# Both rotary products in one VectorE instruction, and a new order of calls, banks and waits in a pipelined attention and feed-forward kernel

**Trace summary.** The page is one execution under the profiler, slowest core; times in us unless marked ns, Lnnn a source line. Parts: engine busy times, 40 slices in busy tenths (PEclk is TensorE's granted clock), DMA queues, the critical chain, the costliest instruction groups (busy, mean ns, idle before and its releaser), DMA issues.

```text
span 483.4 us, 19864 instructions; the slowest of 8 cores (475.8 to 483.4 us)
## 1 busy us (share of the span) xinstructions
PE 432.5 (89%) x8206; PEld 359.4 (74%) x8230; DVE 388.3 (80%) x859; ACT 338.6 (70%) x607; POOL 322.0 (67%) x204
## 2 busy tenths in 40 slices
PE   4475899989999999999989999989999989999974
PEld 4254688868788877878868888878887788887763
DVE  3668788987898998998987899889899879894434
ACT  2343568857878777787877787877878767777653
POOL 3867686694786696796786688769669638553100
PEclk9998989999999999999999999999999989999997
DMA  7704133243142233134244224313322311311200
GB/s 152 189 16 105 43 100 80 64 116 89 47 123 79 68 112 109 40 90 123 51 85 113 67 59 122 99 43 106 90 68 71 89 41 41 78 37 37 66 1 22
DMA packets 32328, 37.84 MB, mean 78 GB/s; under 512 B 5232, under 2 KB 23024, under 8 KB 32240
## 3 DMA queue, kind: packets, MB, share of 16 engines
q1 hardware_dynamic: 32240, 36.58, 29.5%
HBM read 18.21 MB, written 0.26 MB: 38 GB/s over the span
## 4 chain that ended last, share of the span: by engine, by line
PE 81%; issue 7%; ACT 4%; DVE 4%; POOL 2%; DMA 1%; SPq 1%; ACTq 0%; DVEq 0%; POOLq 0%
PE ring L1082 44%; PE pj L1082 14%; PE sc L1082 9%; PE ring L1115 7%; PE ring L1154 5%; DMA qsc_sb<-qsc_dram 1%; PE ring L1225 1%; DVE norm_v L827 1%; ACT sq L575 1%; ACT qT L580 1%; ACT kT L580 1%; SPq L340 1%; DVE t L325 1%; POOL t L496 0%; POOL t L505 0%
## 5 line engine op out<-in xcount | busy, mean ns | idle before, releaser
L505 POOL TENSOR_TENSOR t<-t,norm_r 128x1024 f32<-128x1024 f32 x48 | 90.5, 1906 | 101.7 <-DVE norm_r L798 101.7
L496 POOL TENSOR_TENSOR t<-t 128x1024 f32<-128x1024 f32 x48 | 112.6, 2367 | 3.4 <-DVE t L325 3.3
L815 DVE TENSOR_TENSOR t<-pj,rot 128x512 f32<-128x512 f32 x96 | 66.1, 688 | 21.9 <-ACT sq L575 18.9
L575 ACT ACTIVATE sq<-pj 128x512 f32<-128x512 f32 x96 | 57.4, 598 | 34.3 <-PE pj L1082 34.0
L1082 PEld LDWEIGHTS ring<-pT,v 64*64 64x64 f32 x2304 | 52.6, 135 | 18.5 <-issue 16.5
L325 DVE TENSOR_TENSOR t<-pj,rot 128x512 f32<-128x512 f32 x96 | 65.3, 680 | 0.0
L1082 PE MATMUL ring<-pT,v 64*64 64x32 f32 x2304 | 61.1, 222 | 3.5 <-issue 3.4
L1082 PE MATMUL pj<-w_hi,xs_hi 128*128 128x512 f32 x96 | 47.1, 490 | 16.2 <-DVE xs_lo L955 13.2
L827 DVE TENSOR_REDUCE norm_v<-sq 128x32 f32<-128x2048 f32 x24 | 54.6, 2276 | 0.0
L515 POOL TENSOR_TENSOR pn<-e,den 128x1024 f32<-128x1024 f32 x24 | 45.8, 1908 | 12.8 <-DVE den L891 12.8
L1082 PE MATMUL ring<-pT,v_sb 64*64 64x32 f32 x768 | 51.8, 220 | 0.3 <-issue 0.2
(11 more groups left out here) (119 smaller groups left out, 954.8 us busy)
## 6 DMA issues: line engine op xcount, KB each, us to landing
v<-v_sb SPq DMA_DIRECT2D x96, 128.0 KB, 2.3
wst<-wqkv_dram SPq DMA_DIRECT2D x66, 128.0 KB, 2.7
v<-v_sb SPq DMA_DIRECT2D x84, 64.0 KB, 2.0
wo_sb<-wo_dram SPq DMA_DIRECT2D x24, 128.0 KB, 2.8
wf_sb<-wf_dram SPq DMA_DIRECT2D x18, 134.5 KB, 2.3
wf_sb<-wf_dram SPq DMA_DIRECT2D x6, 134.0 KB, 2.8
qsc_sb<-qsc_dram SPq DMA_DIRECT2D x6, 128.0 KB, 4.8
v<-wqkv_dram SPq DMA_DIRECT2D x6, 128.0 KB, 4.0
```

Of the source, the lines that this page charges most:

```text
L496: nc.gpsimd.tensor_tensor(v, v, t2[:, g, :], ALU.add).then_inc(joined.sem, 1)
L505: nc.gpsimd.tensor_tensor(v, v, norm_r[:, n % NORMS, g * H:g * H + H].unsqueeze(2).to_broadcast([P, H, D]), ALU.mult).then_inc(normed.sem, 1)
L575: nc.scalar.activation(sq[:, c // 2, h:h + 512], pj[c % 2][:], ACT.Square).then_inc(squared.sem, 1)
L815: nc.vector.tensor_tensor(t1[:, n % 2, g, h:h + 512].rearrange("p (h d) -> p h d", h=heads), bank[:].rearrange("p (h d) -> p h d", h=heads ...
```

**Timings so far.**

| what | value |
|---|---|
| median of 2 runs | 484.7 us (483.8 to 485.59) |
| the profiled execution | 485.15 us, span of its slowest core 483.4 us |
| spans of the 8 cores | 475.8 to 483.4 us |
| busy TensorE (matmul) / weight load | 432.5 us (89%) / 359.4 us (74%) |
| busy VectorE / ScalarE / GpSimd | 388.3 us (80%) / 338.6 us (70%) / 322.0 us (67%) |
| chain that ended last | PE 81%, issue 7%, ACT 4%, DVE 4%, POOL 2% |

**Task.**

```python
def rotate_half(x):
    x1, x2 = jnp.split(x, 2, -1)
    return jnp.concatenate([-x2, x1], -1)

def attn_layer(x, Wqkv, qs, ksc, Wo):       # 16 heads of 64, window 32
    q, k, v = split heads of x @ Wqkv
    q = l2norm(q) * qs
    k = l2norm(k) * ksc
    q = q * cos * scale + rotate_half(q) * sin * scale
    k = k * cos * inv + rotate_half(k) * sin * inv
    return local_attention(q, k, v) @ Wo    # each block of 32 sees itself and the one before

def ffn_layer(x, g, bln, W1, b1, W2, b2):
    a, gate = jnp.split((layernorm(x) * g + bln) @ W1 + b1, 2, -1)
    return a * gelu(gate) @ W2 + b2

for i in range(6):
    x = attn_layer(shift_tokens(x), ...) + x
    x = ffn_layer(shift_tokens(x), ...) + x
# the whole: x + causal_attention(xn) * silu(six layers of xn)
```

**Modification.**

- The cosine product and the sine product of 512 columns become one instruction of 2 x 512 columns. The sine product is stored in its place instead of turned by half a head, so its table is turned on the host, and GpSimd's `join` reads it turned.
- Waits that another wait of the same engine already covers are left out, and several waits stand in another order. The one wait for both halves of queries and keys ahead of the mask's product becomes one wait for each half at the products that read it.
- The calls of a slot stand in a new order on TensorE, VectorE, ScalarE and the DMA queue's engine; the jobs of the ring are ordered likewise and nearly all change their bank. The last query transposes, the key transposes and the variance of a step move from the slot after to the end of the slot, the last products of the causal attention come a slot earlier, and the loop has one slot less.

```diff
-DRAIN = 7
+DRAIN = 6
...
 BANKS = 4
-BANK = {"Q": (0, 2,),
-        "K": (0, 1,),
-        "PT": (0, 2,),
-        "V": (1, 3,),
+BANK = {"Q": (1, 3,),
+        "K": (2, 1,),
+        "PT": (2, 0,),
+        "V": (1, 0,),
         "GATE": (1,),
         "VALUE": (2,),
         "OUT": (2,),
-        "U": (0, 3,),
+        "U": (3, 0,),
         "A_QKV": (2,),
-        "A_SCORES": (3,),
-        "A_PT": (3,),
+        "A_SCORES": (0,),
+        "A_PT": (1,),
         "A_MIX": (2,),
-        "A_OUT": (0,),
-        "MEAN": (1,),
-        "VAR": (2,),
-        "SPREAD": (1,),
-        "ATTN": (1,)}
+        "A_OUT": (1,),
+        "MEAN": (0,),
+        "VAR": (3,),
+        "SPREAD": (3,),
+        "ATTN": (3,)}
 
 JOBS = []
 for s in SLOTS:
-    JOBS += [("Q", s - 2, 1),
-             ("K", s - 2, 0),
-             ("K", s - 2, 1),
-             ("A_OUT", s - 4, 0),
-             ("VAR", s - 4, 0),
-             ("A_SCORES", s - 1, 0),
-             ("A_MIX", s - 2, 0),
-             ("SPREAD", s - 4, 0),
+    JOBS += [("SPREAD", s - 4, 0),
              ("PT", s - 3, 0),
              ("PT", s - 3, 1),
              ("GATE", s - 4, 0),
+             ("VALUE", s - 4, 0),
              ("U", s - 3, 0),
              ("U", s - 3, 1),
-             ("VALUE", s - 4, 0),
              ("V", s - 2, 0),
+             ("A_OUT", s - 3, 0),
              ("OUT", s - 4, 0),
              ("ATTN", s - 3, 0),
              ("V", s - 2, 1),
              ("A_QKV", s, 0),
+             ("Q", s - 1, 0),
+             ("Q", s - 1, 1),
              ("MEAN", s - 3, 0),
-             ("Q", s - 1, 0),
-             ("A_PT", s - 1, 0)]
+             ("A_PT", s - 1, 0),
+             ("K", s - 1, 0),
+             ("VAR", s - 3, 0),
+             ("A_SCORES", s, 0),
+             ("K", s - 1, 1),
+             ("A_MIX", s - 1, 0)]
...
-        sq, t1, t2 = sb("sq", [P, 2, HD]), sb("t1", [P, 2, 2, HD]), sb("t2", [P, 2, HD])
+        sq, t12 = sb("sq", [P, 2, HD]), sb("t12", [P, 3, 2, HD])
+        t1, t2 = t12[:, 0:2], t12[:, 2]
...
-        def turned_product(engine, n, g, h, src):
-
-            heads = 512 // D
-            sines = rot[:, n // NT % 2, 1, n % NT, g, :].rearrange("p (s d) -> p s d", s=2)
-            return engine.tensor_tensor(t2[:, g, h:h + 512].rearrange("p (h s d) -> p h s d", h=heads, s=2),
-                                        src.rearrange("p (h s d) -> p h s d", h=heads, s=2)[:, :, ::-1, :],
-                                        sines.unsqueeze(1).to_broadcast([P, heads, 2, D // 2]), ALU.mult)
...
             for s in SLOTS:
                 load_pieces(s + 4, 3)
+                duplicate_values(s + 4, 1)
                 load_pieces(s + 5, 0)
-                duplicate_values(s + 4, 1)
                 load_pieces(s + 5, 1)
-                duplicate_values(s + 5, 0)
                 load_pieces(s + 5, 2)
+                duplicate_values(s + 4, 0)
...
-                v = t1[:, n % 2, g, :]
-                nc.gpsimd.tensor_tensor(v, v, t2[:, g, :], ALU.add).then_inc(joined.sem, 1)
+                v = t1[:, n % 2, g, :].rearrange("p (h s d) -> p h s d", h=H, s=2)
+                turned = t2[:, g, :].rearrange("p (h s d) -> p h s d", h=H, s=2)[:, :, ::-1, :]
+                nc.gpsimd.tensor_tensor(v, v, turned, ALU.add).then_inc(joined.sem, 1)
 
             def normalise(n, g):
                 if not valid(n):
                     return
 
-                pool.wait_ge(norms_made.sem, norms_made.of(n, CHAIN))
                 pool.wait_ge(joined.sem, joined.of(n, g + 1))
+                if g == 0:
+                    pool.wait_ge(norms_made.sem, norms_made.of(n, CHAIN))
...
                 job, c = ("K", n, j), W + P * (n % NT)
-                if n:
-
+                act.wait_ge(ring_filled, filled(job))
+                if n and j == 0:
                     act.wait_ge(scored.sem, scored.of(n - 1, 1))
-                evacuate(job, kT[:, 4 * j:4 * j + 4, c:c + P], quad(job), k_ready)
+                nc.scalar.activation(kT[:, 4 * j:4 * j + 4, c:c + P], quad(job), ACT.Copy).then_inc(k_ready.sem, 1)
...
+                causal_exp(s - 1)
+                probabilities_out(s - 3, 0)
+                probabilities_out(s - 3, 1)
+                gelu(s - 4, 0)
+                gelu(s - 4, 1)
                 gelu(s - 4, 2)
                 warm_exp(s - 3)
-                values_copy(s - 2, 0)
+                next_weights_high(s - 1)
                 values_out(s - 3, 0)
                 values_out(s - 3, 1)
+                first_weights_high(s, 1)
+                values_copy(s - 2, 0)
                 input_high(s)
                 exponentials(s - 2)
-                first_weights_high(s, 1)
                 square(s, 0)
                 values_copy(s - 2, 1)
+                causal_qkv(s)
                 first_weights_high(s, 2)
-                causal_qkv(s)
                 square(s, 1)
                 queries(s - 1, 0)
                 queries(s - 1, 1)
                 centred_squares(s - 3)
+                keys(s - 1, 0)
+                causal_pT(s - 1)
                 square(s, 2)
-                causal_pT(s - 1)
-                keys(s - 1, 0)
                 keys(s - 1, 1)
                 square(s, 3)
                 causal_mixed(s - 1)
-                causal_exp(s)
-                next_weights_high(s - 1)
-                probabilities_out(s - 2, 0)
-                probabilities_out(s - 2, 1)
-                gelu(s - 3, 0)
-                gelu(s - 3, 1)
                 first_weights_high(s, 3)
...
+                dve.wait_ge(squared.sem, squared.of(n, c + 1))
                 if c == 0:
                     dve.wait_ge(rot_ready.sem, rot_ready.of(n, 1))
                 if c % 2 == 0 and n >= 2:
                     dve.wait_ge(ring_filled, filled(("QK"[g], n - 2, 1)))
                 if c % 2 == 0 and n >= 1:
                     dve.wait_ge(joined.sem, joined.of(n - 1, g + 1))
-                dve.wait_ge(squared.sem, squared.of(n, c + 1))
-                tab = rot[:, n // NT % 2, :, n % NT, g, :]
-                bank, heads = pj[c % 2], H // 2
-                nc.vector.tensor_tensor(t1[:, n % 2, g, h:h + 512].rearrange("p (h d) -> p h d", h=heads),
-                                               bank[:].rearrange("p (h d) -> p h d", h=heads),
-                                               tab[:, 0].unsqueeze(1).to_broadcast([P, heads, D]), ALU.mult)
-                turned_product(nc.vector, n, g, h, bank[:]).then_inc(roped.sem, 1)
+                bank, heads = pj[c % 2], 512 // D
+                both = [P, 2, heads, D]
+                nc.vector.tensor_tensor(t12[:, n % 2:3:2 - n % 2, g, h:h + 512].rearrange("p k (h d) -> p k h d", h=heads),
+                                        bank[:].rearrange("p (h d) -> p h d", h=heads).unsqueeze(1).to_broadcast(both),
+                                        rot[:, n // NT % 2, :, n % NT, g, :].unsqueeze(2).to_broadcast(both),
+                                        ALU.mult).then_inc(roped.sem, 1)
...
-                standardise(s - 2)
-                causal_bias(s + 1)
-                affine(s - 2)
-                sums_of_squares(s + 1)
-                maxima(s)
-                gated_values(s - 2, 0)
-                gated_values(s - 2, 1)
-                gated_values(s - 2, 2)
-                subtract(s)
+                rope(s + 1, 3)
                 norms(s + 1, 0)
                 norms(s + 1, 1)
                 causal_reciprocal(s + 1)
                 norms(s + 1, 2)
                 causal_normalise(s + 1)
-                causal_add(s - 2)
                 norms(s + 1, 3)
+                gated_values(s - 2, 0)
+                norms(s + 1, 4)
+                maxima(s)
+                norms(s + 1, 5)
+                gated_values(s - 2, 1)
+                norms(s + 1, 6)
+                gated_values(s - 2, 2)
+                causal_add(s - 1)
+                norms(s + 1, 7)
+                subtract(s)
+                norms(s + 1, 8)
                 layer_output(s - 2)
-                norms(s + 1, 4)
-                norms(s + 1, 5)
-                norms(s + 1, 6)
                 input_low(s + 2)
-                norms(s + 1, 7)
-                norms(s + 1, 8)
+                residual(s - 1)
                 sums(s)
-                residual(s - 1)
+                reciprocals(s)
                 rope(s + 2, 0)
-                reciprocals(s)
                 centre(s - 1)
                 rope(s + 2, 1)
+                variances(s - 1)
                 rope(s + 2, 2)
-                variances(s - 1)
                 causal_max(s + 2)
-                rope(s + 2, 3)
+                causal_bias(s + 2)
+                standardise(s - 1)
+                affine(s - 1)
+                sums_of_squares(s + 2)
...
-                pe.wait_ge(q_ready.sem, q_ready.of(n, 2))
-                pe.wait_ge(k_ready.sem, k_ready.of(n, 2))
                 for c in range(0, HD, 512):
```

(101 more changed lines are left out.)

8 lines of the change are left out of this document (2 added, 6 removed).

**Forecast.** The prediction took TensorE to bound the kernel between the ramps, busy 78.01 and 76.25 of 80 us. Its terms summed as 484.7 - 7 - 1 - 2 = 474.7, given as 475 us, range 465 to 486.

**Outcome.** The kernel now needs 20.4% more time.

The changed kernel takes 581.53 us (median of 11 runs, 578.36 to 583.98), against 485.43 us for the kernel before (median of 10 runs). The ratio is 1.204, with a 95% interval of 1.199 to 1.209: it is slower by a fifth.

A forecast was written before the change was run, and what follows sets the result against it.

The forecast's parts named there:

- VectorE has 8 to 9 us of idle time in 80: VectorE between the ramps: more idle time than TensorE's 2 to 4 us, so little of its saving reaches the end.
- The forecast's opposite case: TensorE, each slot: new order brings another wait, 0.6 us in each of 24, nothing gained, about 499 us; slower chance 0.08.
- The largest term of the forecast, -7 us: TensorE's first score product: its wait for the copy of the keys' second half, about 7 us over 24 steps, vanishes.
- VectorE's gain from the fused product: Rotary products on VectorE: one instruction's fixed part saved, 0.6 us a step, some 15 us in all.
- the forecast of -1 us: End-to-end gain from the fused rotary product, in the ramps, since little of VectorE's saving reaches the end.
- The -2 us from the shorter loop: Last stretch, TensorE busy 4.84 of 14 us: shorter loop and earlier causal products take 2 us off.

**Why the prediction was wrong.**

The forecast was 475 us, with a range of 465 to 486 and 8% for a slower kernel; measured were 581.53 us.

**The main cause.** The new order of VectorE puts the norm chain right behind the last rotary product of a step. The end of that product also releases GpSimd's join of 2.37 us, so instructions 1 and 2 of the chain start under the join and under the weight split (the low part of the next weights) that follows it, and each lasts until the GpSimd instruction ends: 2345 and 1494 ns on average in place of 182 and 193. That is 3.46 us a step and 83 us over 24 steps, which is VectorE's growth from 388.3 to 470.7 us. The gated values of the feed-forward stand behind them on the same engine, and TensorE waits for those; behind such a standstill its granted clock was 0.50. With the last rotary product and the first three norm instructions moved so in the kernel before, and nothing else, it took 591.49 us where it had taken 482.36 to 487.3. Moving the rest of the chain behind the softmax's subtraction in the changed kernel made the two 370 and 192 ns.

The Trainium skill says in "SBUF — State Buffer", section "Who interferes with whom", that a VectorE instruction with two SBUF inputs contends with a GpSimd instruction that reads SBUF, that `tensor_scalar` can do so with one input, and that the later of the two waits until the first has finished. The trace agrees: the `tensor_scalar` and the `tensor_tensor` of the chain (both inputs in SBUF) ended 0.05 us after the GpSimd instruction under which they had started, and the low part of the input ended with it too. From the page of the kernel before that could have been forecast: with the join at 2367 ns behind the product of 680, and the weight split at 1827 ns behind the join, two instructions of 0.2 us become one of 2.3 and one of 1.8.

**The step that failed** is the one that put the cost of the new order on VectorE at nothing. The forecast had "VectorE has 8 to 9 us of idle time in 80", and took it as room that the new order would keep; it counted what the order does to TensorE's waits and never set VectorE's calls beside GpSimd's on one time line. In its place the runs showed 3.46 us more of VectorE a step. The forecast's opposite case came to 499 us and named a wait of TensorE for a projection bank or for the deviations, 0.6 us a slot: the right sign, the wrong mechanism, and a seventh of the size.

**The second miss** was the DMA queue. The forecast did not speak of its new order. Copies of half 0 of the values went behind those of half 1 and behind the loads, and TensorE stood still for 42.8 us with no engine named, nearly all of it ahead of the value products. With the copies put first that fell to 10.7 us; alone it won some 7 us (574.13), and 35 us on top of the moved norm instructions (558.0 to about 523). Either cause covered the other.

**The third** was that a TensorE that waits also slows down. The granted clock over the middle was 0.86 in place of 0.99, and TensorE was busy 40 us more with the same products; with the copies first and both moves on VectorE the clock was 0.99 from 60 to 460 us, and TensorE was busy 439.1 us.

**The gain was mis-sized too.** The largest term of the forecast, -7 us, was a wait of the score products for the second half of the keys, 5.8 us in 19 times by the trace of core 2. TensorE's groups of the kernel before, by shape, on core 0 and then on core 2, show what that was:

```profile
L1082 PE MATMUL sc<-mask_sb,eye_b 128*128 128x512 bf16 x48 | 14.5, 383 | 2.0 <-ACT kT L580 0.5
L1082 PE MATMUL sc<-mask_sb,eye_b 128*128 128x512 bf16 x24 | 9.1, 377 | 7.1 <-ACT kT L580 6.9
```

Every core does 48 of these products, the mask's, with which the scores of a step open, two a step. On cores 2 and 4 half of their records are missing from the trace, and the gap that they leave reads as a wait. The six cores with all the records have 2.0 to 2.2 us of idle time ahead of them in the whole execution, so about 2 us could be won there and not 7. They vanished as forecast: on the six cores of the changed kernel whose traces have all 48 records, the idle time ahead of them is 0.0. The other mis-sized term is VectorE's gain from the fused product. By group times it saved 14.2 us where some 15 had been worked out, but the engine's busy time fell by 3.3 us when the old order had the fused product alone.

**What was right.** The fused product took 1220 ns where 1.2 us had been estimated, and alone in the old order it left the time where it was (484.1 us in one run), which agrees with the forecast of -1 us but can't show it. The join kept its 2.37 us although it reads one input turned. The -2 us from the shorter loop can't be read from these runs.

**What stays open.** With the copies first, the chain behind the subtraction, and the low part ahead of the chain's last instructions, the kernel takes 509.34 us, still 5% over the kernel before. The trace shows the query transposes waiting for GpSimd's scaling, 12.4 us in 20 times over 60 to 460 us, where the changed kernel had 0.2 us from 40 to 540 us. The new order of TensorE wants the scaled heads early; an early norm chain runs into the join, a late one gives them too late. That this explains the whole remainder was not tested, nor were the new banks, ring jobs and left-out waits by themselves.

**What to carry to other kernels.**

Before VectorE's calls are moved, lay them on one time line with GpSimd's, and ask of each GpSimd instruction what releases it and what VectorE does next: in this kernel, what followed well on VectorE behind an instruction that releases GpSimd was work that reads PSUM or reduces, and what did not was small work with all its tensors in SBUF. A short instruction loses most, since it waits for the whole rest of the other one and everything behind it in order waits too. The profile books this as busy time and not as a wait: a group whose mean is ten times that of its neighbours of the same shape is the sign. When two causes wait behind one another, undo both before judging either by its own run. And before a wait of TensorE gets a price, read it on a second core, by the count of its records.

**What the runs showed of the hardware.**

- Which VectorE instructions wait. The timeline of the kernel before, VectorE and then GpSimd:

```profile
265.90 2.28 DVE L827 TENSOR_REDUCE norm_v<-sq 128x32 f32<-128x2048 f32 x1
268.09 1.22 DVE L862 TENSOR_REDUCE mx<-sc 128x16 f32<-128x1024 f32 x1
269.22 0.86 DVE L938 SCALAR_TENSOR_TENSOR gate<-ring,wf_sb,gate 128x128 f32<-128x128 f32 x3
```

```profile
264.46 4.69 POOL L496 TENSOR_TENSOR t<-t 128x1024 f32<-128x1024 f32 x2
269.10 1.84 POOL L474 TENSOR_TENSOR w_lo<-wst,w_hi 128x768 fp32r<-128x768 f32 x1
```

  A reduction of 2048 columns in SBUF, the maxima from PSUM, and the gated values with a tensor in PSUM and one in SBUF all ran under GpSimd's work at the length that they have elsewhere. A reciprocal of 16 columns in SBUF did too: 0.24 us at 277.91 us, under the scaling. Those that waited had all their tensors in SBUF: a `tensor_scalar` and a `tensor_tensor` of 32 columns, and a `tensor_tensor` of 128 columns (0.29 us alone, 1.17 under the scaling).
- Norm instruction 2 was slow where something ran on GpSimd behind the join: in the changed kernel it took 1736 to 1779 ns in the 17 records from 60 to 430 us, all in steps with a weight split, and had a median of 194 ns in the 5 from 440 us on, where the weight split runs only at 441 and 462 us.
- GpSimd did not slow down in turn: its join took 2367 ns before and 2366 ns after.
- The clock fell just after the standstills: TensorE was idle for 1.82 us up to 259.02 us and for 1.77 us from 262.50 to 264.40, and the granted clock, 1.00 up to there, was 0.67 and then 0.50 in the products that followed and back at 1.00 in the stretch from 268.50 us.
